# Expert feed-forward on 512 instead of 256 tokens per step, with the output accumulator split by column halves

### What is the reference?

```python
logits = xf @ router_w.T
...
combine = jnp.zeros((N, E), dtype=x.dtype).at[jnp.arange(N)[:, None], topk_idx].add(topk_probs)
h = gelu_new(jnp.einsum('nc,ech->neh', xf, w_fc) + b_fc)      # C = 1024, H = 4096, E = 8
out = jnp.einsum('neh,ehc->nec', h, w_proj) + b_proj
y = jnp.einsum('nec,ne->nc', out, combine)
```

### Which lines change?

The token step becomes 512 (`TW`), so that a quarter has 4 steps (`NT5`) instead of 8. A hidden chunk is one 128x512 tile. `ps_y` keeps its four banks, but holds four token tiles by 512 output columns, where it held two by 1024. The projection therefore runs twice in a step, once for each half of the columns (`dh`), both into the same `ps_y`; each half waits until VectorE has emptied all four tiles of the half before. VectorE's additions are 128x512, four for each half. GpSimd's waits are rescaled.

```diff
+    TW = 512 if T >= 512 else T
+    NT5 = max(1, T // TW)
+    NSB = TW // 128
...
-          nc.psum_tensor("ps_y", [128, nsub, 1024], F32) as ps_y,
+          nc.psum_tensor("ps_y", [128, 4, 512], F32) as ps_y,
...
-                        gp.wait_ge(K.sems["HG"], b_hg + (i - 1) * NTT * JQ)
+                        gp.wait_ge(K.sems["HG"], b_hg + (i - 1) * NT5 * JQ)
...
-                        gp.wait_ge(K.sems["YP"], b_yp + (i - 1) * NTT)
+                        gp.wait_ge(K.sems["YP"], b_yp + (i - 1) * NT5 * 2)
...
-                for tt in range(NTT):
-                    v.wait_ge(K.sems["YP"], b_yp + i * NTT + tt + 1)
-                    for sub in range(nsub):
-                        tile = tt * nsub + sub
-                        ins = v.scalar_tensor_tensor(
-                            AX[:, tile * 1024:(tile + 1) * 1024],
-                            ps_y[:, sub, :],
...
+                for tt in range(NT5):
+                    for dh in range(2):
+                        v.wait_ge(K.sems["YP"], b_yp + (i * NT5 + tt) * 2 + dh + 1)
+                        for sub in range(NSB):
+                            tile = tt * NSB + sub
+                            xsl = AX[:, tile * 1024 + dh * 512:tile * 1024 + dh * 512 + 512]
+                            ins = v.scalar_tensor_tensor(
+                                xsl, ps_y[:, sub, :],
...
-                            ins = te.matmul(ps_a[:, it % 2, 0:256],
+                            ins = te.matmul(ps_a[:, it % 2, 0:TW],
                                             wfc_c(i, j)[:, dci * 128:(dci + 1) * 128],
-                                            lnT(dci)[:, tt * 256:tt * 256 + 256],
+                                            lnT(dci)[:, tt * TW:(tt + 1) * TW],
...
-                    if i * NTT + tt >= 1:
-                        te.wait_ge(K.sems["YE"], b_ye + (i * NTT + tt) * nsub)
-                    for j in range(JQ):
-                        for sub in range(nsub):
-                            for n2 in range(2):
-                                ins = te.matmul(ps_y[:, sub, n2 * 512:(n2 + 1) * 512],
-                                                WB[:, j * 256 + sub * 128:j * 256 + sub * 128 + 128],
-                                                wpj_c(i, j)[:, n2 * 512:(n2 + 1) * 512],
+                    for dh in range(2):
+                        gt2 = (i * NT5 + tt) * 2 + dh
+                        if gt2 >= 1:
+                            te.wait_ge(K.sems["YE"], b_ye + gt2 * NSB)
+                        for j in range(JQ):
+                            for sub in range(NSB):
+                                ins = te.matmul(ps_y[:, sub, :],
+                                                WB[:, j * TW + sub * 128:j * TW + sub * 128 + 128],
+                                                wpj_c(i, j)[:, dh * 512:(dh + 1) * 512],
...
-                        ins = s.activation(WB[:, j * 256:(j + 1) * 256],
-                                           ps_a[:, it % 2, 0:256], AF.Gelu_apprx_tanh,
+                        ins = s.activation(WB[:, j * TW:(j + 1) * TW],
+                                           ps_a[:, it % 2, 0:TW], AF.Gelu_apprx_tanh,
```

More of the change, by code:

```diff
@@ L1262, in emit_moe @@
     JQ = 8
+    TW = 512 if T >= 512 else T
+    NT5 = max(1, T // TW)
+    NSB = TW // 128
     equarters = [(e, q) for e in range(NE) for q in range(4)]
-    NI = len(equarters)
     def bfc_cols(e):
@@ L1332, in _ @@
                     K.inc(ins, "BFV")
-                for tt in range(NTT):
-                    v.wait_ge(K.sems["YP"], b_yp + i * NTT + tt + 1)
-                    for sub in range(nsub):
-                        tile = tt * nsub + sub
-                        ins = v.scalar_tensor_tensor(
-                            AX[:, tile * 1024:(tile + 1) * 1024],
-                            ps_y[:, sub, :],
[L1340 to L1344, removed]
+                for tt in range(NT5):
[6 more added lines that the diff above has]
+                                xsl, ps_y[:, sub, :],
+                                SM[:, 128 + 8 * tile + e:129 + 8 * tile + e],
+                                xsl, op0=ALU.mult, op1=ALU.add)
+                            K.inc(ins, "YE")
+                        v.wait_ge(K.sems["YE"], K.c["YE"])
                 if q == 3:
@@ L1364, in _ @@
                         it = tt * JQ + j
-                        git = i * NTT * JQ + it
+                        git = i * NT5 * JQ + it
                         if git >= 2:
@@ L1368, in _ @@
                         for dci in range(8):
-                            ins = te.matmul(ps_a[:, it % 2, 0:256],
+                            ins = te.matmul(ps_a[:, it % 2, 0:TW],
                                             wfc_c(i, j)[:, dci * 128:(dci + 1) * 128],
-                                            lnT(dci)[:, tt * 256:tt * 256 + 256],
+                                            lnT(dci)[:, tt * TW:(tt + 1) * TW],
                                             start=(dci == 0), stop=(dci == 7))
                         K.inc(ins, "HP")
-                    te.wait_ge(K.sems["HG"], b_hg + i * NTT * JQ + (tt + 1) * JQ)
+                    te.wait_ge(K.sems["HG"], b_hg + i * NT5 * JQ + (tt + 1) * JQ)
                     if tt == 0:
                         te.wait_ge(K.sems["WPL"], b_wpl + 16 * JQ * (i + 1))
-                    if i * NTT + tt >= 1:
-                        te.wait_ge(K.sems["YE"], b_ye + (i * NTT + tt) * nsub)
-                    for j in range(JQ):
-                        for sub in range(nsub):
-                            for n2 in range(2):
-                                ins = te.matmul(ps_y[:, sub, n2 * 512:(n2 + 1) * 512],
-                                                WB[:, j * 256 + sub * 128:j * 256 + sub * 128 + 128],
-                                                wpj_c(i, j)[:, n2 * 512:(n2 + 1) * 512],
+                    for dh in range(2):
[7 more added lines that the diff above has]
+                                                wpj_c(i, j)[:, dh * 512:(dh + 1) * 512],
                                                 start=(j == 0), stop=(j == JQ - 1))
-                    K.inc(ins, "YP")
+                        K.inc(ins, "YP")
         @b.scalar
@@ L1392, in _ @@
                     s.wait_ge(K.sems["BFV"], b_bfv + e + 1)
-                for tt in range(NTT):
+                for tt in range(NT5):
                     for j in range(JQ):
                         it = tt * JQ + j
-                        git = i * NTT * JQ + it
+                        git = i * NT5 * JQ + it
                         s.wait_ge(K.sems["HP"], b_hp + git + 1)
-                        if i * NTT + tt >= 1:
-                            s.wait_ge(K.sems["YP"], b_yp + i * NTT + tt)
-                        ins = s.activation(WB[:, j * 256:(j + 1) * 256],
-                                           ps_a[:, it % 2, 0:256], AF.Gelu_apprx_tanh,
+                        if i * NT5 + tt >= 1:
+                            s.wait_ge(K.sems["YP"], b_yp + (i * NT5 + tt) * 2)
+                        ins = s.activation(WB[:, j * TW:(j + 1) * TW],
+                                           ps_a[:, it % 2, 0:TW], AF.Gelu_apprx_tanh,
                                            bias=bfc_cols(e)[:, JQ * q + j:JQ * q + j + 1])
```

### What did one profiled run look like?

How to read it: one execution, slowest core, us unless ns; L and a number is a source line. 1 busy time by engine, 2 the same in 40 slices (tenths; PEclk the granted TensorE clock), 3 DMA queues, 4 the chain that set the end, 5 groups by cost and what they waited for, 6 DMA issues and landing times. The chain is left out here.

```text
span 8822.0 us, 103642 instructions; the slowest of 8 cores (8797.3 to 8822.0 us)
## 1 busy us (share of the span) xinstructions
PE 5689.9 (64%) x37531; PEld 3229.6 (37%) x37531; DVE 1895.0 (21%) x4123; ACT 2102.4 (24%) x3114; POOL 789.0 (9%) x936
## 2 busy tenths in 40 slices
PE   2664444444598998989899898989845444442134
PEld 1222222222355555555555555555512111121031
DVE  4400000014212112121211212121253111123521
ACT  1123333331122222222222222222222232221011
POOL 2810000000111100100111011011000000001010
PEclk9765555556799999999999999999966555555556
DMA  3000000001333312312332232233010000003033
GB/s 98 10 1 1 1 1 1 1 1 48 40 39 40 39 23 37 40 23 36 40 39 29 31 40 29 30 40 39 1 53 1 1 0 1 1 25 87 3 59 96
DMA packets 354357, 247.77 MB, mean 28 GB/s; under 512 B 283262, under 2 KB 287486, under 8 KB 353864
## 3 DMA queue, kind: packets, MB, share of 16 engines
q0 software_dynamic: 328400, 172.33, 14.8%
q1 hardware_dynamic: 25464, 68.82, 2.2%
HBM read 378.84 MB, written 33.56 MB: 47 GB/s over the span
## 5 line engine op out<-in xcount | busy, mean ns | idle before, releaser
L1369 PE MATMUL ps_a<-AA,AB 128*128 128x256 bf16 x16384 | 1899.9, 274 | 240.1 <-ACT WB L1400 193.4
L1382 PE MATMUL ps_y<-AC,WB 128*128 128x512 bf16 x8192 | 1809.1, 379 | 231.5 <-ACT WB L1400 230.5
L1369 PEld LDWEIGHTS ps_a<-AA,AB 128*128 128x128 bf16 x16384 | 1505.8, 98 | 646.8 <-issue 252.0
L1400 ACT ACTIVATE WB<-ps_a,SM 128x256 bf16<-128x256 f32 x2048 | 970.5, 474 | 3092.6 <-PE ps_a L1369 2860.8
L1337 DVE SCALAR_TENSOR_TENSOR AXA<-ps_y,SM,AXA 128x1024 f32<-128x1024 f32 x512 | 633.8, 1279 | 3281.4 <-PE ps_y L1382 3281.4
L490 ACT ACTIVATE AXA<-ps_sc_l,SM 128x2048 bf16<-128x2048 f32 (+3 forms) x512 | 843.3, 1647 | 1685.2 <-PE ps_sc_l L458 1685.2
L1382 PEld LDWEIGHTS ps_y<-AC,WB 128*128 128x128 bf16 x8192 | 783.0, 98 | 1203.0 <-issue 295.9
L469 PE MATMUL ps_ctx_l<-AC,AXA 128*128 128x65 bf16 x6272 | 403.3, 234 | 1070.0 <-ACT AXA L490 567.4
L469 PEld LDWEIGHTS ps_ctx_l<-AC,AXA 128*128 128x128 bf16 x6272 | 338.0, 124 | 1480.0 <-issue 1480.0
L458 PE MATMUL ps_sc_l<-AB,AXA 128*128 128x512 bf16 x1664 | 766.2, 599 | 0.3
L1291 POOL DMA_DIRECT2D AB<-L_ffn_w_fc x256 | 225.1, 911 | 3604.9 <-ACT WB L1400 3484.3
(11 more groups left out here) (324 smaller groups left out, 2769.8 us busy)
## 6 DMA issues: line engine op xcount, KB each, us to landing
AB<-L_ffn_w_fc POOLq DMA_DIRECT2D x256, 256.0 KB, 7.9
AC<-L_ffn_w_proj POOLq DMA_DIRECT2D x256, 256.0 KB, 12.5
x_park<-AXA SPq DMA_DIRECT2D x48, 512.0 KB, 2.7
S<-x_park SPq DMA_DIRECT2D x48, 512.0 KB, 3.4
AXA<-x SPq DMA_DIRECT2D x16, 512.0 KB, 14.4
y<-AXA SPq DMA_DIRECT2D x16, 512.0 KB, 5.2
AXA<-L_ffn_Wih POOLq DMA_DIRECT2D x24, 256.0 KB, 3.8
AXA<-L_ffn_Whh POOLq DMA_DIRECT2D x24, 256.0 KB, 3.9
```

The source lines that it names most:

```text
L1369: ins = te.matmul(ps_a[:, it % 2, 0:256], wfc_c(i, j)[:, dci * 128:(dci + 1) * 128], lnT(dci)[:, tt * 256:tt * 256 + 256], start=(dci == 0 ...
L1382: ins = te.matmul(ps_y[:, sub, n2 * 512:(n2 + 1) * 512], WB[:, j * 256 + sub * 128:j * 256 + sub * 128 + 128], wpj_c(i, j)[:, n2 * 512:(n2 ...
L1400: ins = s.activation(WB[:, j * 256:(j + 1) * 256], ps_a[:, it % 2, 0:256], AF.Gelu_apprx_tanh, bias=bfc_cols(e)[:, JQ * q + j:JQ * q + j + 1])
```

### How fast was the old version?

| | |
|---|---|
| time, median of 3 runs | 8912.68 us (8817.13 to 8966.97) |
| profiled execution | time 8823.6 us, span 8822.0 us |
| cores, spans | 8797.3 to 8822.0 us, mean granted clock 0.774 to 0.781 |
| TensorE matmuls, busy | 5689.9 us (64%) |
| ScalarE busy | 2102.4 us (24%) |
| VectorE busy | 1895.0 us (21%) |
| hidden matmuls (line 1369) | 16384, from 2288.4 to 6374.0 us |
| projection matmuls (line 1382) | 8192, busy 1809.1 us |

### Faster or slower?

New time over old: 1.0447, so slower.

The kernel became slower: median 9297.6 us of 9 runs (9202.84 to 9387.49), ratio to before 1.0447 with an interval of 1.0393 to 1.05. In some executions the cores of one die were granted a lower clock; the ratios leave these out, the medians do not, and where a profile shows such a die, a core of the other die is read. The profiled execution took 9202.84 us, with spans of 9171.3 to 9201.3 us; on the slowest core that is 379 us more than before (9201.3 - 8822.0).

A forecast was written before the change was run, and what follows sets the result against it. TensorE was taken to set the expert stage's pace: a 3.4 us hole less 1.3 us saved, +2.1 us in 128 steps (+265 us), some 12 us back. 8913 + 253 was rounded down to 9150 us, between 9050 and 9270.

The forecast's parts named there:

- the hole: Between the column halves TensorE stands still while VectorE empties the four banks: 3.4 us a step.
- the half clock: After the idling TensorE's clock may be lower: 2.2 us more in every step, which would be 9430 us.
- the ends of experts: At seven expert ends TensorE runs two chunks of double width ahead: some 12 us back.
- what the change saves: Expert stage: 64 hidden matmuls of 512 columns for 128 of 256, one gelu wait fewer: 1.3 us saved a step.
- The four additions: VectorE's 512-wide additions in the hole: about 0.72 us each, 2.9 us for four.
- The way back to TensorE: From VectorE's end to TensorE's restart, read from the last gelu's end: 0.25 us of the hole.
- The other way to end, within 2%: Additions halve fully to 0.62 us, gelu wait doesn't grow: +1.45 us a step, about 9086 us; chance 0.18.

### Why was the prediction right in its direction and too small in its size?

**The main cause.** The change puts both column halves of a step into the same four PSUM banks. TensorE must stand still between them until VectorE has emptied all four; and in most steps its clock falls to half after that. The forecast was 9150 us, 2.7% over before's 8913; the kernel took 9297.6 us, and compared like with like 4.5% more than before. Three runs and the trace give the parts, for 512 tokens: 2 x 15.11 us before; 28.88 us with the change's tiles but no hole (token tiles outermost, whole kernel 0.976 of before); 32.01 us with the hole at the full clock (2378.97 - 2346.96 in the changed kernel); 33.70 us with the hole and the half clock (4057.57 - 4023.87). So the wider tiles save 1.3 us, the hole costs 3.1, and the half clock 1.7.

**The sum.** 128 steps times 1.8 us (3.13 - 1.34) make 229 us, and 101 slow restarts times 1.69 make 171: 400 us, against 379 in the profiles. The other 21 are the other way; 10 of them are at the ends of experts, where TensorE's wait for the gelu fell from 193.4 to 183.6 us in all (the forecast had some 12 us there), and the rest I did not trace.

**Right: what the change saves.** The forecast was 1.3 us a step from half as many, wider hidden matmuls and one gelu wait fewer. Measured 1.34. That is better than its working: the terms as written (64 matmuls at 0.216 us, 0.88 and 0.2 us of gelu wait) add up to 14.9 us and not to the 15.1 that the forecast used, and would save 1.5. What they leave out is that a row of 512-wide matmuls ends 0.16 us later than its count times 0.216 (7.07 against 6.91 us in a projection of the kernel before); with the hole gone, the stretch measured 15.07 us (4029.04 - 4013.97).

**Right, a little large: the hole.** The forecast was 3.4 us; it is 3.13. The four additions take 2.73 us together, since each begins before the one ahead has ended (four times 0.744 would be 2.98); 2.9 had been taken. The way back to TensorE is 0.15 us (4031.04 + 2.73 to 4033.92), not the 0.25 read from the gelu's way. Over 128 steps the difference is some 35 us, so without the fall of the clock the kernel would have been faster than forecast, not slower. (The forecast's 2.1 us net in 128 steps make 269 us, where it wrote 265, and 8913 + 253 was rounded down from 9166 to 9150; neither explains the miss.)

**Wrong: the clock was left out of the sum.** The prediction named the half clock as a way upwards, at 2.2 us in every step and 9430 us, but its 9150 us and its upper bound of 9270 were for a clock that holds. It gave no row for putting this term at nothing: it had read a fall of the clock only after 24.65 us of idling and no row with an idle time near 3 us. The runs showed in its place: after 2.98 us of idling TensorE restarts at half clock in 101 of 128 steps, at 1.69 us each, 171 us in all. With the hole kept but filled with 14 matmuls that nobody reads the slow restarts are gone and the kernel is 172 us faster, 9020.8 us on the median core of a die, which is 2.4% over the 8808.8 of the same die before; the forecast was 2.7% (9150 / 8913). So the sum was sound for what it counted, and the missing term is about four tenths of the loss that the steps add up to (171 of 400 us).

The Trainium skill, "TensorE: Matmul & The Clock Gate", section "A second HAM failure mode: psum-queue depth-cycling", describes a kernel in which TensorE idles between groups of matmuls as it goes round its PSUM banks, so that its clock swings between the two levels. This trace agrees: 1.00 ahead of the hole, 0.57 in the 3.7 us after it, 0.98 then.

**The other way to end, within 2%.** The prediction had it at 9086 us, if additions halved fully to 0.62 us and the gelu didn't grow. The addition took 0.744 us and the gelu grew by 0.21: neither condition came.

### What carries over to other kernels?

When an accumulator is split so that the second part reuses the banks of the first, ask in which order the banks fill: with the tile outermost the first bank was free 4.2 us before it was needed again, and the same tiles went from 4.5% slower to 2.4% faster (interval 1.7 to 3.0%). Price a new hole on TensorE twice, once for its length and once for the clock after it; with the column split alone, on 256-token steps, TensorE idled 1.66 us and kept its clock after all but one of 256 holes, while 2.98 us lost it in four of five. Matmuls that nobody reads, issued into the hole, tell the two apart.

### What was not expected of the hardware?

Idle stretches of the same length end differently: 2.98 us of idling was followed by the half clock in 101 of 128 steps, and by the full clock in 27, on the same core in neighbouring steps. The 27 are spaced rather evenly, mostly with three to five of the others between them; what decides it no run here shows. The granted clock reads 1.00 during the hole itself, and about half only after it, so a clock averaged over the stage hardly betrays it: 0.94 with the holes, 0.98 with them filled.
